# The front of a transformer layer: one shared list of work against an order of its own for each engine

### What does this kernel compute?

```python
xn = _layernorm(x)                                  # mean and variance over the 1024 channels
s = _L0_attn_ref(xn, ...)                           # latent attention:
    kv_c = xn @ W_kv; kv_c = kv_c * rsqrt(mean(kv_c ** 2) + EPS) * g_kv      # 256 channels
    q_c = xn @ W_q                                                           # 512 channels
    k_content, v, q_content = kv_c @ W_kdec, kv_c @ W_vdec, q_c @ W_qdec     # 16 heads of 64
    k_rope, q_rope = rotate(xn @ W_krope), rotate(q_c @ W_qrope)             # 16 heads of 32
    attn = softmax(causal(q @ k.T / sqrt(96))); s = (attn @ v) @ W_o
g = silu(_L0_ffn_ref(xn, ...))                      # two layers: local attention, then a gated MLP
return x + s * g
```

### Which lines change?

Each engine gets its own order of the front's work, from a function that walks planned durations and needs. The norm sums are entries of two products each, four for x and four for its squares in each block, and use two PSUM banks in place of four. The sums of the squares of keys and queries (`nbm`) leave the ring of four banks for the two banks that became free, and each of their products is an entry of its own. A value product has 512 columns in place of 256. The last step of the rotation, a sum, is done by GpSimd for even pieces and VectorE for odd ones (all by GpSimd before); the rotated pieces are squared by ScalarE (VectorE before).

```diff
-    fplan = []
...
-    f_stats(0)
-    for i in range(4):
-        fplan.append(("lap0", 0, i))
-    f_first(0, None)
-    f_stats(1)
-    f_second(0, 1)
...
+    def ready_order(ops, urgent, end_of, units, depth, arrive):
+        engines = ("PE", "DVE", "ACT", "POOL", "SP")
+        order = {e: [] for e in engines}
+        turn = {}
+        for k in sorted(ops):
+            turn.setdefault(k[0], []).append(k)
+        done, free, banks, now = dict(arrive), dict.fromkeys(engines, 0.0), [], 0.0
+        while any(turn.values()):
+            for e in engines:
+                while free[e] <= now:
+                    able = [q[0] for q in turn.values() if q and ops[q[0]][0] == e
+                            and all(done.get(x, 1e9) <= now for x in ops[q[0]][2])
+                            and not (q[0][0] in units and len(banks) >= depth
+                                     and done.get(banks[-depth], 1e9) > now)]
+                    if not able:
+                        break
+                    k = min(able, key=lambda k: (urgent.get(k[0], urgent.get(k[:2])), k[1:]))
+                    turn[k[0]].pop(0)
+                    order[e].append(k)
+                    if k[0] in units:
+                        banks.append(end_of(k))
+                    free[e] = now if e == "SP" else now + ops[k][1]
+                    done[k] = now + ops[k][1] + (0.36 if e == "PE" else 0.16)
+                    if e == "SP":
+                        break
+            now = min([x for x in done.values() if x > now] + [x for x in free.values() if x > now])
+        return order
...
+            fops["sqA", b, i] = ("ACT", 1.05, [("x", b, i)] + ([("lsq",) + divmod(n - 2, 4)] if n > 1 else []))
+            fops["lsx", b, i] = ("PE", 2.0, [("x", b, i)] + free_pair)
+            fops["lsq", b, i] = ("PE", 2.0, [("sqA", b, i)] + free_pair)
+            fops["lapS", b, i] = ("DVE", 1.5, [("lnV", b, 0), ("sqA", b, i)])
+            fops["lapM", b, i] = ("DVE", 1.5, [("lnA", b), ("lapS", b, i)])
+            fops["xcA", b, i] = ("ACT", 1.05, [("lapM", b, i)])
...
+        fops[("rpA",) + ev] = ("ACT", 1.2, [("rp",) + ev] + old3)
+        fops[("rpV",) + ev] = ("DVE", 0.7, [("rpA",) + ev] + old3)
+        fops[("rpS",) + ev] = ("POOL", 1.35, [("rpA",) + ev])
+        fops[("rpE",) + ev] = ("DVE" if m % 2 else "POOL", 1.2 if m % 2 else 1.45,
+                               [("rpS",) + ev, ("rpV",) + ev] + old4)
+        fops[("rpD",) + ev] = ("SP", 2.2, [("rpE",) + ev])
+        fops[("rpQ",) + ev] = ("ACT", 0.6, [("rpE",) + ev] + ([("nbm", G - 1, j)] if G else []))
...
+    forder = ready_order(fops, furgent, f_unit_end, f_end, 4, farrive)
...
+                for q in range(2):
+                    c = 2 * i + q
                     o = c * (T + 1) + 1 + b * 512
-                    mm = e.matmul(bank(2 * (b % 2)), onesf[:, :], y[:, o:o + 512],
+                    so = (i % 2) * 1024 + q * 512
+                    src = y[:, o:o + 512] if kind == "lsx" else sqr0[:, so:so + 512]
+                    mm = e.matmul(bank(0 if kind == "lsx" else 1), onesf[:, :], src,
                                   start=(c == 0), stop=(c == 7))
...
-                    mm = e.matmul(pf[:, 0:256], kvn[:, o:o + 128],
-                                  wvdec[:, k * 1024 + g * 256:k * 1024 + g * 256 + 256],
+                    mm = e.matmul(pf, kvn[:, o:o + 128], wvdec[:, k * 1024 + hf * 512:k * 1024 + hf * 512 + 512],
                                   start=(k == 0), stop=(k == 1))
...
-                e.tensor_tensor(out=sqb[:, j * 512:(j + 1) * 512], in0=fst[r % 4][:, :], in1=fst[r % 4][:, :],
-                                op=ALU.mult).then_inc(S("rq_v"), 1)
+            elif kind == "rpEo":
+                r = ropes.index(ev[1:])
+                e.wait_ge(S("rs_g"), r + 1)
+                e.wait_ge(S("rt_v"), r + 1)
+                if r >= 4:
+                    e.wait_ge(S(f"rd{r % 4}"), 16 * (r // 4))
+                    e.wait_ge(S("rq_a"), r - 3)
+                e.tensor_tensor(out=fst[r % 4][:, :], in0=t1b[r % 3][:, :], in1=rotb[r % 3][:, :],
+                                op=ALU.add).then_inc(S("ra_v"), 1)
...
+            elif kind == "rpQ":
...
+                e.activation(out=sqb[:, j * 512:(j + 1) * 512], in_=fst[r % 4][:, :],
+                             func=AF.Square).then_inc(S("rq_a"), 1)
```

More of the change, by code:

```diff
@@ L211, in xbc @@
         return XB[:, o:o + n]
-    fplan = []
[L215 to L253, removed]
-    f_stats(0)
-    for i in range(4):
-        fplan.append(("lap0", 0, i))
-    f_first(0, None)
-    f_stats(1)
-    f_second(0, 1)
[L261 to L276, removed]
-        for tt in range(16):
[L278 to L291, removed]
@@ new lines, in rope_g, with cont_g @@
+    def rope_g(b, ty, m):
+        return 2 * b + ty, m
+    def cont_g(ty, m, b):
+        return 8 + 8 * ty + m, b
+    fops = {}
+    for b in range(4):
+        old = [("lapM", b - 1, 3)] if b else []
+        for i in range(4):
+            n = 4 * b + i
+            fops["sqA", b, i] = ("ACT", 1.05, [("x", b, i)] + ([("lsq",) + divmod(n - 2, 4)] if n > 1 else []))
+            free_pair = [("lnV", b - 1, 1)] if b and i == 0 else []
+            fops["lsx", b, i] = ("PE", 2.0, [("x", b, i)] + free_pair)
[3 more added lines that the diff above has]
+            fops["xcA", b, i] = ("ACT", 1.05, [("lapM", b, i)])
+            fops["qc", b, i] = ("PE", 1.72, [("xcA", b, 3), ("w", "wq")])
+            fops["qcA", b, i] = ("ACT", 0.6, [("qc", b, i)])
+        fops["lnV", b, 0] = ("DVE", 1.35, [("lsx", b, 3)] + old)
+        fops["lnV", b, 1] = ("DVE", 0.75, [("lsq", b, 3), ("lnV", b, 0)])
+        fops["lnA", b] = ("ACT", 1.35, [("lnV", b, 1)])
+        for m in range(2):
+            fops["kv", b, m] = ("PE", 1.72, [("xcA", b, 3), ("w", "wkv")])
+            fops["kvV", b, m] = ("DVE", 0.7, [("kv", b, m)] + ([("kvn", b - 1)] if b else []))
+            fops["kvq", b, m] = ("ACT", 0.6, [("kvV", b, m)] + ([("kvs", b - 1)] if b else []))
+        fops["kvs", b] = ("PE", 2.0, [("kvq", b, 1)])
+        fops["kvsA", b] = ("ACT", 1.35, [("kvs", b)] + ([("kvn", b - 1)] if b else []))
+        fops["kvn", b] = ("DVE", 1.5, [("kvsA", b)])
@@ new lines, in build_program @@
+    ropes = [(b, ty, m) for b in range(4) for ty in range(2) for m in range(4)]
+    for r, ev in enumerate(ropes):
+        b, ty, m = ev
+        G, j = rope_g(*ev)
+        old3 = [("rpE",) + ropes[r - 3]] if r > 2 else []
+        old4 = [("rpD",) + ropes[r - 4], ("rpQ",) + ropes[r - 4]] if r > 3 else []
+        fops[("rp",) + ev] = ("PE", 0.87 if ty else 1.72, [("qcA", b, 3), ("w", "wqrope")] if ty
+                              else [("xcA", b, 3), ("w", "wkrope")])
+        fops[("rpA",) + ev] = ("ACT", 1.2, [("rp",) + ev] + old3)
[5 more added lines that the diff above has]
+        fops[("rpQ",) + ev] = ("ACT", 0.6, [("rpE",) + ev] + ([("nbm", G - 1, j)] if G else []))
@@ new lines, in build_program, with rope_add @@
+    rope_end = [("rpE", 3, 1, 2), ("rpE", 3, 1, 3)]
+    def rope_add(r):
+        return ("ra_g", "ra_v")[r % 2], r // 2 + 1
+    conts = [(ty, m, b) for ty in range(2) for m in range(8) for b in range(4)]
+    for i, ev in enumerate(conts):
+        ty, m, b = ev
+        G, j = cont_g(*ev)
+        row = 8 * ty + m
+        old = [("cD", row - 3)] + [("ctQ",) + conts[k] for k in (i - 12,)] if row > 2 else rope_end
+        fops[("ct",) + ev] = ("PE", 0.87 if ty else 0.43, [("rpA", 3, 1, 3), ("w", "wqdec")] if ty
+                              else [("kvn", 3), ("rpA", 3, 1, 3), ("w", "wkdec")])
+        fops[("ctE",) + ev] = ("DVE" if b % 2 else "ACT", 0.7 if b % 2 else 0.6, [("ct",) + ev] + old)
+        fops[("ctQ",) + ev] = ("DVE" if b % 2 else "POOL", 0.6 if b % 2 else 1.1,
+                               [("ctE",) + ev] + ([("nbm", max(G - 2, 7), j)] if G != 9 else rope_end))
+        if b == 3:
+            fops["cD", row] = ("SP", 3.6, [("ctE",) + conts[i - 1], ("ctE",) + ev])
@@ new lines, in build_program @@
+    for G in range(24):
+        for j in range(4):
+            src = ("rpQ", G // 2, G % 2, j) if G < 8 else ("ctQ", (G - 8) // 8, (G - 8) % 8, j)
+            fops["nbm", G, j] = ("PE", 0.22, [src] + ([("nbV", G - 2)] if G > 1 and j == 0 else []))
+        fops["nbV", G] = ("DVE", 0.7, [("nbm", G, 3)])
+    for hf in range(2):
+        for tt in range(16):
+            g = 2 * hf + tt // 8
+            fops["v", hf, tt] = ("PE", 0.43, [("kvn", 3), ("w", "wkdec")] + ([("vD", g - 1)] if g else []))
+            fops["vE", hf, tt] = ("DVE" if tt % 2 else "ACT", 0.7 if tt % 2 else 0.6,
+                                  [("v", hf, tt), ("kvn", 3)] + ([("vD", g - 1)] if g else []))
+            if tt % 8 == 7:
+                fops["vD", g] = ("SP", 6.0, [("vE", hf, tt - 1), ("vE", hf, tt)])
@@ new lines, in build_program, with side_of @@
+    for k in [k for k in fops if k[0] in ("rpE", "ctE", "ctQ", "vE")]:
+        side = k[0] + ("o" if k[-1] % 2 else "e")
```

(226 more changed lines are left out.)

235 lines of the change are left out of this document (77 added, 158 removed).

### What did one profiled run look like?

One profiled execution on the slowest core, in us unless ns is written; L12 is line 12 of the kernel. 1 busy time (PEld: TensorE's weight loads), 2 busy tenths in 40 slices (PEclk: granted clock), 3 DMA queues, 4 the chain that ended last, 5 costly groups with the idle time before them and its releaser, 6 DMA issues.

```text
span 2136.1 us, 28954 instructions; the slowest of 8 cores (2118.2 to 2136.1 us)
## 1 busy us (share of the span) xinstructions
PE 1931.1 (90%) x9014; PEld 827.4 (39%) x9014; DVE 830.5 (39%) x1085; ACT 1033.2 (48%) x1356; POOL 564.2 (26%) x426
## 2 busy tenths in 40 slices
PE   6676789799889999999999889889999999999995
PEld 2232333234334444444444334334444444444442
DVE  2545574654765222222221473765322222222232
ACT  2344332447855158841251257675327762147770
POOL 0424544733636000000000660555200000000015
PEclk8888799889999999999999889899999999999998
DMA  9200543110214634614517210303643544465338
GB/s 215 79 12 30 97 180 109 50 31 21 41 20 70 120 53 86 116 36 79 97 33 128 55 40 21 50 1 60 118 67 65 101 82 78 79 120 117 78 90 242
DMA packets 96255, 169.11 MB, mean 79 GB/s; under 512 B 41840, under 2 KB 55280, under 8 KB 94576
## 3 DMA queue, kind: packets, MB, share of 16 engines
q0 software_dynamic: 19584, 84.94, 24.0%
q1 hardware_dynamic: 75232, 81.81, 14.0%
q10 hardware_dynamic: 1296, 0.52, 0.1%
HBM read 214.43 MB, written 29.36 MB: 114 GB/s over the span
## 4 chain that ended last, share of the span: by engine, by line
PE 70%; DVE 8%; issue 6%; ACT 5%; DMA 4%; POOL 4%; SPq 1%; DVEq 0%; ACTq 0%; POOLq 0%
PE P L945 23%; PE P L970 13%; PE P L987 6%; PE P L1004 5%; PE P L830 4%; PE P L838 3%; PE P L861 3%; PE P L909 3%; DMA x_ld<-xT 2%; PE P L880 2%; PE P L890 2%; PE P L711 2%; ACT pm L1513 1%; PE P L770 1%; PE P L735 1%
## 5 line engine op out<-in xcount | busy, mean ns | idle before, releaser
L945 PE MATMUL P<-XB,w1r 128*128 128x512 bf16 (+1 forms) x2752 | 597.6, 378 | 4.3 <-DVE mid L1269 4.1
L945 PEld LDWEIGHTS P<-XB,w1r 128*128 128x128 bf16 (+1 forms) x2752 | 268.3, 98 | 333.0 <-issue 9.8
L970 PE MATMUL P<-mid,w2r 128*128 128x512 bf16 (+1 forms) x1408 | 353.0, 379 | 0.4 <-DMA w2r<-w2h 0.4
L1513 ACT ACTIVATE pm<-P,bnd 128x1024 bf16<-128x1024 f32 (+1 forms) x320 | 305.2, 985 | 96.8 <-PE P L987 92.9
L1496 ACT ACTIVATE glu<-P,pcol 128x512 bf16<-128x512 f32 (+1 forms) x176 | 119.9, 685 | 369.6 <-PE P L945 368.7
L1269 DVE SCALAR_TENSOR_TENSOR mid<-P,pcol,glu 128x512 bf16<-128x512 f32 (+1 forms) x176 | 131.6, 750 | 402.4 <-ACT glu L1496 402.4
L970 PEld LDWEIGHTS P<-mid,w2r 128*128 128x128 bf16 (+1 forms) x1408 | 132.9, 97 | 172.9 <-issue 31.0
L1436 ACT ACTIVATE PB<-P,bnd 128x1024 bf16<-128x1024 f32 x144 | 152.2, 1088 | 67.7 <-PE P L909 34.1
L987 PE MATMUL P<-qh,kh 96*128 96x512 bf16 (+3 forms) x640 | 170.7, 347 | 6.7 <-ACT pm L1513 6.2
L1004 PE MATMUL P<-pm,vh 128*128 128x512 bf16 (+3 forms) x640 | 169.7, 346 | 3.7 <-DVE pm L1289 3.5
L1643 POOL DMA_DIRECT2D w1r<-w1h x80 | 43.0, 538 | 439.1 <-PE P L945 431.0
(11 more groups left out here) (156 smaller groups left out, 2277.4 us busy)
## 6 DMA issues: line engine op xcount, KB each, us to landing
w1r<-w1h POOLq DMA_DIRECT2D x88, 512.0 KB, 6.3
w2r<-w2h POOLq DMA_DIRECT2D x32, 704.0 KB, 8.8
x_ld<-xT SPq DMA_DIRECT2D x32, 256.0 KB, 6.2
out<-o_st SPq DMA_DIRECT2D x32, 256.0 KB, 5.4
y<-xT SPq DMA_DIRECT2D x3, 2048.0 KB, 15.0
QW<-wqkvh POOLq DMA_DIRECT2D x6, 1024.0 KB, 15.1
v_scratch<-vst SPq DMA_DIRECT2D x4, 1024.0 KB, 5.9
kc_scratch<-cst SPq DMA_DIRECT2D x8, 512.0 KB, 3.6
```

The source lines that it names most:

```text
L945: mm = e.matmul(bank(2 * (i % 3) + q)[0:mw, :], wb[:, k * 256 + q * 128:k * 256 + q * 128 + mw], xbc(k, tb * 512, 512), start=(k == 0), st ...
L970: mm = e.matmul(bank(6 + j % 2), W2R[ch % 2][0:kp, k * 128:k * 128 + 128], mid[0:kp, k * 1024 + blk * 512:k * 1024 + blk * 512 + 512], sta ...
L1513: e.activation(out=pm[i % 3][:, lo:hi], in_=P1[:, (i % 2) * 1024 + lo:(i % 2) * 1024 + hi], func=AF.Exp, bias=bnd[:, 20:21], scale=MLA_SCA ...
```

### How long did it take before?

| | |
|---|---|
| time, lowest of three runs | 2138.56 us |
| time, median and highest of three runs | 2240.16 us, 2339.34 us |
| profiled execution, its time | 2137.94 us |
| profiled execution, span of the slowest core | 2136.1 us |
| granted TensorE clock, mean of that core | 0.947 |
| TensorE busy in the span | 1931.1 us (90%) |
| TensorE busy in the first 300 us | 209.84 us (70%) |
| VectorE, ScalarE, GpSimd busy in the span | 39%, 48%, 26% |

### What did the forecast say?

TensorE was taken to set the front's end, with 61.1 us of waits on the path. Savings of 46 us of waits, 7 to 8 us of values and about 6 us of slow products, in sum about 60 us, gave 2078 us, range 2048 to 2112.

### Did it help?

Run time went down by 3.0%.

The kernel took 2073.54, 2076.81 and 2082.43 us after the change, against 2138.56 and 2144.63 us before: a ratio of 0.9701, 95% interval 0.9642 to 0.9761. The median of 2240.16 us in the first table holds runs in which the cores of one die ran at a lower clock; such runs are left out of every comparison here. The profiled execution took 2073.54 us where it took 2137.94 us before, 64 us less. The earlier trace rows are of core 7, the slowest before; the rows after are of core 5, the slowest then. Before, the two differed by at most 1.6 us in each of TensorE's waits, so where a sum needs one core, core 5 is taken for both.

A forecast was written before the change was run, and what follows sets the result against it.

The forecast's parts named there:

- the front: The first 348 us, up to where TensorE starts the next stage's values; the change was said to act there.
- the fixed orders will leave new small waits: In the front: the reason given why only three quarters of the 61.1 us of TensorE waits would go.
- the sum: All savings expected in the front together: about 60 us of the profiled 2138 us.
- Three quarters of 61.1 us of waits go, 46 us: TensorE's front waits: 20.5 us in norm sums, 33.5 us for VectorE's squares, 7.1 us for a bank; 46 us go.
- Values in 512 columns, 7 to 8 us: Value products in the front: 64 instead of 128, priced like the content keys' 16.9 us against 24.6, saving 7 to 8 us.
- Slow products, 6 us: TensorE products slowed after gaps, such as norm sums at 8.56 us against 7.03; fewer gaps save about 6 us.
- What follows the front stays as it is: Everything after the front was expected to take the same time as before.
- The way to be slower: VectorE's order fits planned, not real durations; rotation still stops TensorE, front grows some 10 us, to 2150 us; slower: chance 0.05.

### Where the prediction held, and which step failed

The main cause: each engine walks an order of its own instead of one list shared by all. With the shared list put back and everything else of the change kept, the kernel took 2131.43 us, 0.9986 of the kernel before (0.9967 to 1.0005), and the front 346.4 us where it lasted 348.3 us before and 291.9 us after. In the list a norm step stood between two rotated pieces, and VectorE and ScalarE, each in list order, waited for one another once per piece, 7.4 us a round. The own orders are not all of the gain: with the rotation's squares and sums back on their old engines, and the cut sums and wider values kept, 31 of the 56 us were left.

The step that failed: "the fixed orders will leave new small waits". The new waits are few and long, and the two largest are for transfers, which the prediction did not count. On core 5 the wait for x grew from 8.1 to 20.2 us, and one of 7.9 us came in among the values, behind a store that took 21.10 us where the plan, the list pass's own forecast, has 3.6 us; 20 us in all.

- **The time.** Predicted were 2078 us and about 60 us off the profiled 2138 us; measured were 2073.54 to 2082.43 us, and 64 us between the two profiled executions. The front gave 56.4 us of it, on average over the cores. That the total came out so near is in part luck: the front fell short of the sum, and 4.8 us came from behind it, where nothing was expected.
- **Three quarters of 61.1 us of waits go, 46 us.** The mechanism held; what went and what came new were both more than stated. The waits for squares in the small products, for squares in the norm sums and for a bank in the rotation fell from 61.3 us to 7.5 + 1.5, 2.1 and 1.5 us on core 5: 48.7 us went. The waits for normalized values, which the prediction left out, fell from 9.5 to 0.6 us. But TensorE's idle time fell by 41.1 us only, for the 20 us of new waiting. The one for x is at the front's start: the new order sums the second block before it takes up products of the first, which begin at 48.18 us and not at 30.29 us. The plan has x of the second block at 36 us, and TensorE got it at 40.22 us, behind a transfer of 25.32 us in the chain of waits.
- **Which part of the change does it.** The prediction named the own orders, the cut norm sums and the moved work in one sentence and gave them no shares. The shares differ widely. With the norm sums left whole, at their old places, the front grew by 6 us. With squares and sums put back on their old engines it grew by 25 us; but with the shared list the moved work, wider values and new banks together gained only 1.9 us, which the differences between cores in that run (340.4 to 355.5 us) do not tell from nothing. The moved work pays only where the order lets it.
- **Values in 512 columns, 7 to 8 us.** Mis-sized: with 256 columns put back the front was 5.6 us longer. TensorE's products alone fell from 24.8 to 19.3 us. The price per product was taken from the content keys, 16.9 us for 64; the values took 19.3 us for 64.
- **Slow products, 6 us.** The size is about right, the place is not. The mean granted clock of core 5's front, a mix of the two levels 1.2 and 2.4 GHz, rose from 0.86 to 0.93, and TensorE's busy time fell by 10.5 us, of which the values are 5.5 us. The norm sums, which the prediction took as its example, did not get faster: 65.6 us before and 68.0 us after. The latents (`kv`) fell from 20.6 to 14.5 us and the rotated queries from 19.2 to 15.3 us; other products took longer.
- **What follows the front stays as it is.** Nearly: 4.8 of the 61.2 us came from behind it, which no run here takes apart.
- **The way to be slower,** VectorE's work in an order that fits planned and not real durations, did not come about on VectorE. In small it did on ScalarE: its order has a square of the second block's x before the first block's last two casts, because the plan has x at 36 us, and on six of eight cores it stood there for 2.2 to 6.0 us. As a whole the plan held: where runs changed the front, its differences and the chip's went together: 6.1, 5.2, 16.7, 21.2 and 25.6 us planned, 5.9, 5.6, 20.9, 25.0 and 32.4 us measured.

The Trainium skill, "Perfetto Trace Analysis", section "Optimization Strategies", advises to optimize the engines that keep the matmul engine waiting. The trace agrees as to where to look. But VectorE was busy for 182 of the 346 us of the front and ScalarE for 127, and with lighter work for VectorE in the old order the front lost 1.9 us; it was the order that had to change.

### What carries over to other kernels?

When the engine that sets the end waits for engines that are themselves half idle, follow the chain of waits around one round: if it goes back and forth between two in-order engines, give each an order of its own before moving work or making it faster. Try the moved work again in the new order: it was worth 1.9 us together with two other changes in the old order, and putting it back cost 25 us in the new one. A list pass over planned durations missed the length of the front by 21 us here (270.7 planned, 291.9 measured), but ranked five variants as the chip did, two of them close to a tie; it is a cheap first test of an arrangement. Give it the arrival of transfers as measured: a fixed order that counts on x at 36 us stands still when x comes at 40 us, with other work ready to be done.

### What did the runs show of the hardware?

A VectorE square of 128x512 bf16 with both inputs in SBUF, shortest record 0.41 us, took 9.83 us beside eight back-to-back GpSimd instructions when sums and squares of the rotated pieces were both put back; the other cores have such a square too (9.827 to 9.839 us on all eight). The Trainium skill, "SBUF — State Buffer", section "Who interferes with whom", says that a VectorE instruction with two SBUF inputs contends with a GpSimd instruction that reads SBUF; by its section "SBUF: two separate sides", whichever starts first has the shared pair of ports for the whole instruction, and the other blocks. The trace agrees that one waits while the other runs, and shows more: the wait did not end with the GpSimd instruction it met but lasted until the run of eight was over, and that run ended where GpSimd's next instruction needed this very square.
